# Scores and bias products over all 128 rows: a zero-padded key buffer and a selector of ones

## The chip, the cores and the metric

The kernel runs on one core of one Trainium2 chip. The metric is the time of one execution on the device in microseconds, the median of several runs. Engines are named as in the profile: PE is TensorE (its products), PEld its weight loads, DVE VectorE, ACT ScalarE, POOL GpSimd, SP SyncE, which issues the DMAs.

## What is computed

One layer of a decoder over x of 8 x 512 x 512 in three blocks, each with a residual and a LayerNorm behind it: an attention block (causal, linear in the keys, with cosine weights; 16 heads of 32) with its MLP, cross attention of 8 heads of 64 from the context to x, and a product with quantized rows. The two places that the change touches are the projections of the first block, with their biases,

```python
qkv = x @ qkv_w + qkv_b          # and at its end: output @ out_w + out_b
q, k, v = jnp.split(qkv, 3, axis=-1)
```

and the scores of the second, where a mask is laid over the keys of the context but not over those of x itself:

```python
kv = jnp.concatenate([xn @ W_kv, ln @ W_kv], axis=1)
...
sim = jnp.einsum("bhid,bhjd->bhij", qn, kn)
full_mask = jnp.pad(mask, ((0, 0), (0, nl)), constant_values=True)
sim = jnp.where(full_mask[:, None, None, :], sim, neg)
attn = jax.nn.softmax(sim.astype(jnp.float32), axis=-1)
```

## The kernel before

The program is four parts one after the other: `attention_phase`, `mlp_phase`, `projection_phase` (queries, keys and values of the cross attention, stored to DRAM) and `cross_phase`. Each runs over the 8 batch rows in a hardware loop. Every engine has its own instruction stream, written out by hand in an order that a list fixes, and semaphores tie them together. Nearly every float32 operand is split in a high and a low half (names ending in `_h` and `_l`), and a product of two such operands is three products, added up in one bank of PSUM (`three_products`, L127 to L129).

**Attention part.** One turn of the loop takes 16 heads. For a head h the order has its scores ("s", L710, on stacks of 96 rows), and two heads later its values ("o", L725). Between them stand the projections of the next heads' keys and queries ("k", "q": L667), of the last turn's output ("y": L676) and of the next turn's values ("v": L656), and transposes of the next x ("x", L650). A projection begins with its bias product: `biases` holds, in 128 rows of which four are in use, the value and output biases (high half in row 0, low half in row 32) and the query and key biases (rows 64 and 96); the bias product takes the 64 rows that it needs, against `ones`, 128 rows of ones. Twelve products of 128 rows follow on the same bank. POOL sets `ones` and other constants by memsets at the start (L383 to L391) before it takes its part of the first normalization (L397).

**Cross part.** A turn takes 8 heads; its first turn has no output work, the later ones also put through the output work of the batch row before ("y", "x", "z" and the normalizations between). A head m has eight steps k; each transposes a tile of the probabilities ("p", L1851), and, two steps late, multiplies it with the values ("o", L1860 and L1861). In four of the steps one tile of the next head's scores is made ("s", L1841 to L1844): 128 queries against 1024 keys, in two banks. `QS` holds the queries, its part 0 the high half in rows 0 to 63 and again in 64 to 127, its part 1 the low half in rows 0 to 63 and a one in row 64. `KS` holds the keys, high half in rows 0 to 63 and low half in rows 64 to 127. `KM` holds, for keys 512 to 1023 alone, the high half of the keys and in row 64 the mask row. For each tile of scores DVE finds the extreme (L1743), ACT takes the exponential (L1678); for each transposed tile ACT rounds it (L1688) and DVE makes the low half (L1749). PE's instruction stream in this place:

```python
pe.matmul(ps[:, b + 1, :], q[1][0:MASKED, :], KM[:, p, :], start=True, stop=False)
pe.matmul(ps[:, b, :], q[1][0:D2, :], KS[0:D2, p, 0:L], start=True, stop=False)
pe.matmul(ps[:, b + 1, :], q[0], KS[:, p, L:KV], start=False, stop=True)
pe.matmul(ps[:, b, :], q[0], KS[:, p, 0:L], start=False, stop=True).then_inc(full[b], 1)
```

MASKED is 96 and D2 is 64. The buffers of a head (index p) are loaded by five DMAs of SP (`load_qk`, L1546 to L1550) as soon as the head two before it has been scored (`scored`); the values follow (L1553). POOL's memsets of KM and QS (L1601 to L1605) come before the first loads. Two more chains of a turn are spoken of below: POOL quantizes the rows `XN` (L1647, L1651), which PE then transposes (L1884), and POOL's normalizations (L112, L119).

Of the kernel before, what the change touches and what calls it, by code (L numbers as in the profile page):

```python
# [5 lines left out]
F32 = mybir.dt.float32  # L6
# [125 lines left out]
def attention_phase(nc, sem, banks, x, qkv_w, qkv_b, out_w, out_b, norm1_w, ident_d, table_d, h_d):  # L132
# [46 lines left out]
    with ExitStack() as ctx:  # L179
        def sb(name, shape, dt=F32):  # L180
            return ctx.enter_context(nc.sbuf_tensor("a_" + name, shape, dt))
# [12 lines left out]
        biases = sb("biases", [P, 2 * E], F32R)  # L194
        ones = sb("ones", [P, L], F32R)
        eps_rows = sb("norm_eps", [P, 1])
        minus_half = sb("minus_half", [P, TT])
# [184 lines left out]
        def _(pool):  # L382
# [3 lines left out]
            for t in range(TT):  # L386
                pool.memset(V[:, t, :, 2, :].bitcast(F32), 1.0).then_inc(preset, 1)
                pool.memset(V_all[:, t, H1 // 2 * PAIR:H1 // 2 * PAIR + D1].bitcast(F32), 1.0).then_inc(preset, 1)
            pool.memset(ones[:, :].bitcast(F32), 1.0).then_inc(preset, 1)
            pool.memset(cT_h[:, :, :].bitcast(F32), 0.0).then_inc(preset, 1)  # L390
            pool.memset(cT_l[:, :, :].bitcast(F32), 0.0).then_inc(preset, 1)  # L391
            pool.wait_ge(preset, PRESET + 3)
            pool.sem_inc(c_ready, 1)
# [45 lines left out]
        def _(act):  # L439
# [30 lines left out]
            for s, (_, hi, _) in enumerate(pieces):  # L470
                act.wait_ge(w_loaded[s % 2], 16 * (s // 2 + 1))
                act.activation(hi, staged(s, hi), ACT.Copy).then_inc(w_rounded, 1)
            act.wait_ge(preset, PRESET + 3)
            for t in range(TT):
# [52 lines left out]
        def _(dve):  # L527
# [39 lines left out]
            for s, (_, hi, lo) in enumerate(pieces):  # L567
                dve.wait_ge(w_rounded, s + 1)
                dve.tensor_tensor(lo, staged(s, hi), hi.bitcast(F32), ALU.subtract).then_inc(w_split, 1)
            dve.wait_ge(preset, PRESET + 3)  # L570
            for t in range(TT):
# [71 lines left out]
        def _(pe):  # L643
# [9 lines left out]
            def project_values(t, b, emptied):  # L653
                pe.wait_ge(free[b], emptied)
                c, w = slice(t * P, (t + 1) * P), slice(2 * E, 3 * E)
                pe.matmul(bank[b][:, :], ones[0:2 * D1, 0:P], biases[0:2 * D1, 0:E], start=True, stop=False)  # L656
                for f in range(FT):
                    ins = three_products(pe, bank[b][:, :], (xT_h[:, f, c], xT_l[:, f, c]),
                                         (w_qkv_h[:, f, w], w_qkv_l[:, f, w]), False, f == FT - 1)
                ins.then_inc(full[b], 1)  # L660

            def project_keys(which, c, b, emptied):

                pe.wait_ge(free[b], emptied)
                first = "qk".index(which) * E + c % NC * P
                col = slice(first, first + P)
                pe.matmul(bank[b][:, :], biases[2 * D1:P, col], ones[2 * D1:P, :], start=True, stop=False)  # L667
                for f in range(FT):
                    ins = three_products(pe, bank[b][:, :], (w_qkv_h[:, f, col], w_qkv_l[:, f, col]),
                                         (xT_h[:, f, :], xT_l[:, f, :]), False, f == FT - 1)  # L670
                ins.then_inc(full[b], 1)

            def project_out(t, b, emptied):
                pe.wait_ge(free[b], emptied)
                c = slice(t * P, (t + 1) * P)
                pe.matmul(bank[b][:, :], ones[0:2 * D1, 0:P], biases[0:2 * D1, E:2 * E], start=True, stop=False)  # L676
                for f in range(FT):
                    ins = three_products(pe, bank[b][:, :], (cT_h[:, f, c], cT_l[:, f, c]),
                                         (w_out_h[:, f, :], w_out_l[:, f, :]), False, f == FT - 1)
                ins.then_inc(full[b], 1)  # L680
# [5 lines left out]
            pe.wait_ge(w_split, len(pieces))  # L686
            pe.wait_ge(preset, PRESET + 3)
            pe.wait_ge(b_ready, 2)
# [645 lines left out]
def cross_phase(nc, sem, banks, x1_d, mask_d, a, ident_d, q_d, k_d, v_d, rows_d, out_d):  # L1334
# [6 lines left out]
    HELD = ('y', 'x', 'z', 'i', 'o')  # L1341
    MASKED = D2 + 32

# [101 lines left out]
    with ExitStack() as ctx:  # L1445
# [19 lines left out]

        KM = sb("KM", [MASKED, 2, L], F32R)
        VS = sb("VS", [P, 2, KT, P], F32R)
# [74 lines left out]
        def _(sp):  # L1542
            def load_qk(b, h, p):
# [4 lines left out]
                sp.dma_start(KS[:, p, :].bitcast(F32), k_d[bass.ds(m * P, P), :]).then_inc(qk_loaded[p], 16)  # L1548
                sp.dma_start(KM[0:D2, p, :].bitcast(F32), k_d[bass.ds(m * P, D2), L:KV]).then_inc(qk_loaded[p], 16)
                sp.dma_start(KM[D2:D2 + 1, p, :].bitcast(F32), rows_d[bass.ds(b, 1), :]).then_inc(qk_loaded[p], 16)  # L1550

# [46 lines left out]
        def _(pool):  # L1598
            pool.memset(minus_half[:, :], -0.5).then_inc(preset, 1)
            pool.wait_ge(preset, 1)  # L1600
            pool.memset(KM[D2:MASKED, :, :].bitcast(F32), 0.0).then_inc(preset, 1)  # L1601
            pool.wait_ge(preset, 2)
            pool.memset(QS[D2:MASKED, :, 1, :].bitcast(F32), 0.0).then_inc(preset, 1)
            pool.wait_ge(preset, 3)
# [208 lines left out]
        def _(pe):  # L1813
# [12 lines left out]
            def turn(i, work):  # L1826
# [3 lines left out]
                for what, m, k in order:  # L1830
                    n = f"{what}{m}.{k}"
                    if what == "s":
# [7 lines left out]
                        q = [QS[:, p, part, k * P:(k + 1) * P] for part in range(2)]  # L1840
                        pe.matmul(ps[:, b + 1, :], q[1][0:MASKED, :], KM[:, p, :], start=True, stop=False)  # L1841
                        pe.matmul(ps[:, b, :], q[1][0:D2, :], KS[0:D2, p, 0:L], start=True, stop=False)  # L1842
                        pe.matmul(ps[:, b + 1, :], q[0], KS[:, p, L:KV], start=False, stop=True)  # L1843
# [121 lines left out]
```

## Time and profile before

| | us |
|---|---|
| median of 3 runs | 3663.2 |
| lowest, highest | 3662.78, 3666.97 |
| the profiled execution, on the device | 3678.37 |
| its span, first to last instruction | 3676.6 |

| engine | busy, share of the span |
|---|---|
| PE | 87% |
| PEld | 67% |
| DVE | 53% |
| ACT | 45% |
| POOL | 39% |

In the span the attention part ends near 930 us, the MLP part near 1720, the projection part near 2450 and the cross part at the end. A product's start is measured and its end is modelled, so that the pace of PE is read from one start to the next. Idle time that is ended by "issue" is time in which an engine waited for nothing that the profile shows. The granted clock is that of TensorE, as a share of 2.4 GHz; it has two levels, 1.2 and 2.4.

### The profile page before, as it was taken

How to read it: one execution, taken by the hardware profiler on the slowest of the kernel's cores; microseconds unless marked ns; L12 is line 12 of the kernel's file. 1: busy time of each engine (PE TensorE's matmuls, PEld its weight loads, DVE VectorE, ACT ScalarE, POOL GpSimd, SP SyncE). 2: the span in 40 equal slices, each digit the busy share in tenths (PEclk: the TensorE clock that was granted, in tenths of full speed). 3: DMA queues.
4: the chain of work that ended last, by engine and by line, in shares of the span. 5: the costliest groups of instructions: out<-in, count | busy, mean ns of one | idle time of the engine just before them, and what ended most of it. 6: DMA issues, size and time to landing. Idle time of an engine off the chain costs nothing. (4 is left out here: it accounts for less than half of the span.)

```text
span 3676.6 us, 46383 instructions
## 1 busy us (share of the span) xinstructions
PE 3202.6 (87%) x14332; PEld 2467.7 (67%) x14332; DVE 1937.2 (53%) x3186; ACT 1660.6 (45%) x2915; POOL 1436.5 (39%) x1095
## 2 busy tenths in 40 slices
PE   5989999888499999997788999938999999999993
PEld 3777777776388888886667777735666666666662
DVE  3565655565322222221555555536777787687772
ACT  2665665566211111111334334425666566566561
POOL 1676666666133333332333322330133233233244
PEclk9999999999799999998888888868999999999996
DMA  3333333333400000001156566564433333333331
GB/s 102 93 103 89 99 82 85 89 85 88 135 35 34 34 34 34 34 34 38 66 165 177 152 159 159 145 178 115 115 105 106 106 107 106 106 103 101 108 103 39
DMA packets 219981, 353.79 MB, mean 96 GB/s; under 512 B 27817, under 2 KB 95921, under 8 KB 219906
## 3 DMA queue, kind: packets, MB, share of 16 engines
q1 hardware_dynamic: 219906, 353.00, 33.0%
q8 instruction: 22, 0.36, 0.0%
q14 instruction: 53, 0.43, 0.0%
HBM read 191.28 MB, written 110.12 MB: 82 GB/s over the span
## 5 line engine op out<-in xcount | busy, mean ns | idle before, releaser
L423 POOL TENSOR_TENSOR a_pT_l<-a_pT,a_pT_h 128x512 fp32r<-128x512 f32 (+1 forms) x384 | 419.9, 1123 | 278.8 <-ACT a_pT_h L513 277.9
L1688 ACT ACTIVATE c_pT_h<-c_ps 128x512 fp32r<-128x512 f32 x512 | 302.0, 596 | 294.3 <-PE c_ps L1851 254.9
L1749 DVE TENSOR_TENSOR c_pT_l<-c_ps,c_pT_h 128x512 fp32r<-128x512 f32 x512 | 338.9, 681 | 95.7 <-ACT c_pT_h L1688 95.7
L1743 DVE TENSOR_REDUCE c_nmax<-c_ps 128x1 f32<-128x1024 f32 x260 | 315.9, 1215 | 91.5 <-PE c_ps L1844 91.1
L903 ACT ACTIVATE m_g_f<-m_bank,m_b 128x512 f32<-128x512 f32 x128 | 88.0, 688 | 571.3 <-PE m_bank L129 571.3
L939 DVE CAST m_g_h<-m_g_f 128x512 fp32r<-128x512 f32 x128 | 70.5, 555 | 515.0 <-ACT m_g_f L903 515.0
L1851 PE MATMUL c_ps<-c_ident,c_pr 128*128 128x128 f32 x2048 | 317.9, 279 | 13.4 <-DVE c_oT L1761 8.8
L857 POOL TENSOR_TENSOR m_g_l<-m_g_f,m_g_h 128x512 fp32r<-128x512 f32 x128 | 165.8, 1297 | 394.3 <-DVE m_g_h L939 394.3
L1851 PEld LDWEIGHTS c_ps<-c_ident,c_pr 128*128 128x128 f32 x2048 | 259.3, 144 | 84.9 <-issue 11.2
L1678 ACT ACTIVATE c_pr<-c_ps,c_nmax 128x1024 f32<-128x1024 f32 x260 | 289.6, 1114 | 47.3 <-DVE c_nmax L1743 45.9
L513 ACT ACTIVATE a_pT_h<-a_pT 128x512 fp32r<-128x512 f32 (+1 forms) x384 | 189.0, 550 | 262.0 <-PE a_bank L725 233.2
L1860 PE MATMUL c_ps<-c_pT_l,c_VS 128*128 128x512 f32 x512 | 232.9, 455 | 61.4 <-DVE c_pT_l L1749 54.5
L606 DVE TENSOR_TENSOR a_pT<-a_bank,a_table 128x512 f32<-128x512 f32 (+3 forms) x512 | 214.4, 481 | 30.7 <-PE a_bank L710 11.4
L1167 POOL TENSOR_TENSOR p_rms<-p_rms,p_minus_half 128x96 f32<-128x96 f32 x8 | 125.4, 15673 | 234.5 <-DVE p_rms L1266 234.5
L1861 PE MATMUL c_ps<-c_pT_h,c_VS 128*128 128x512 f32 x512 | 206.0, 402 | 0.0
L127 PE MATMUL m_bank<-m_w_h,m_g_l 128*128 128x512 f32 x512 | 203.2, 397 | 2.7 <-POOL m_g_l L857 2.7
L127 PE MATMUL m_bank<-m_xT_h,m_w_l 128*128 128x512 f32 x512 | 202.7, 396 | 1.6 <-DVE m_xT_l L927 1.6
L129 PE MATMUL m_bank<-m_xT_h,m_w_h 128*128 128x512 f32 x512 | 202.6, 396 | 0.0
L128 PE MATMUL m_bank<-m_w_l,m_g_h 128*128 128x512 f32 x512 | 202.6, 396 | 0.0
L128 PE MATMUL m_bank<-m_xT_l,m_w_h 128*128 128x512 f32 x512 | 202.5, 396 | 0.0
L129 PE MATMUL m_bank<-m_w_h,m_g_h 128*128 128x512 f32 x512 | 202.3, 395 | 0.0
L1860 PEld LDWEIGHTS c_ps<-c_pT_l,c_VS 128*128 128x128 f32 x512 | 98.4, 192 | 103.2 <-DVE c_pT_l L1749 85.5
(235 smaller groups left out, 7737.1 us busy)
## 6 DMA issues: line engine op xcount, KB each, us to landing
c_KS<-k_halves SPq DMA_DIRECT2D x67, 512.0 KB
c_VS<-v_halves SPq DMA_DIRECT2D x66, 512.0 KB, 4.2
v_halves<-p_V SPq DMA_DIRECT2D x8, 4096.0 KB, 12.8
c_QS<-q_halves SPq DMA_DIRECT2D x67, 256.0 KB
a_QS<-a_q_h SPq DMA_DIRECT2D x262, 64.0 KB, 2.0
a_KS<-a_k_h SPq DMA_DIRECT2D x262, 64.0 KB, 2.0
k_halves<-p_kT_h SPq DMA_DIRECT2D x16, 1024.0 KB, 12.6
k_halves<-p_kT_l SPq DMA_DIRECT2D x16, 1024.0 KB, 16.4
```

The lines of the kernel that those rows point to most:

```text
L127: pe.matmul(out, ll, rh, start=first, stop=False)
L128: pe.matmul(out, lh, rl, start=False, stop=False)
L129: return pe.matmul(out, lh, rh, start=False, stop=last)
L423: pool.tensor_tensor(pT_l[:, m % 2, piece(j)], pT[:, m % 2, piece(j)], pT_h[:, m % 2, piece(j)].bitcast(F32), ALU.subtract).then_inc(pl_re ...
L606: ins = dve.tensor_tensor(pT[:, m % 2, at:at + size], b[:, col:col + size], table[:, 0:size], ALU.mult)
L1678: act.activation(pr[:, m % 2, k, :], ps[:, b:b + 2, :].rearrange("p a k -> p (a k)"), ACT.Exp, bias=nmax[:, 0, at:at + 1], scale=-1.0, acc ...
L1688: act.activation(pT_h[:, (m * KT + k) % RING, :], bank[bank_of(n)], ACT.Copy).then_inc(ph_ready, 1)
L1743: dve.tensor_reduce(nmax[:, 0, at:at + 1], ps[:, b:b + 2, :].rearrange("p a k -> p (a k)"), AX, ALU.min)\
L1749: dve.tensor_tensor(pT_l[:, slot, :], bank[bank_of(n)], pT_h[:, slot, :].bitcast(F32), ALU.subtract)\
L1851: ins = pe.transpose(bank[b][:, t * P:(t + 1) * P], pr[:, m % 2, t, k * P:(k + 1) * P], ident[:, :])
L1860: pe.matmul(bank[7], v, pT_l[:, slot, :], start=k == 0, stop=False)
L1861: pe.matmul(bank[7], v, pT_h[:, slot, :], start=False, stop=k == KT - 1).then_inc(pv_done, 1)
```

## The change

The score products and the bias products all get 128 rows. `KM` becomes 128 rows of all 1024 keys: the high half of the keys in rows 0 to 63, the mask row in row 64 for keys 512 to 1023, zeros elsewhere; L1841 and L1842 both read it, against the whole of `q[1]`, whose rows 65 to 127 are zero. In the attention part the bias products take all 128 rows of `biases`, against `ones`, which now has zeros in rows 0 to 63 and ones below (queries and keys), or against a new tile `ones_top` with ones in rows 0 to 63 and zeros below (values and output). The number of products is unchanged.

```diff
+        ones_top = sb("ones_top", [P, P], F32R)
...
-            pool.memset(ones[:, :].bitcast(F32), 1.0).then_inc(preset, 1)
             pool.memset(cT_h[:, :, :].bitcast(F32), 0.0).then_inc(preset, 1)
             pool.memset(cT_l[:, :, :].bitcast(F32), 0.0).then_inc(preset, 1)
-            pool.wait_ge(preset, PRESET + 3)
+            pool.memset(ones[:, :].bitcast(F32), 0.0).then_inc(preset, 1)
+            pool.memset(ones_top[:, :].bitcast(F32), 0.0).then_inc(preset, 1)
+            pool.wait_ge(preset, PRESET + 4)
+            pool.memset(ones[2 * D1:P, :].bitcast(F32), 1.0).then_inc(preset, 1)
+            pool.wait_ge(preset, PRESET + 5)
+            pool.memset(ones_top[0:2 * D1, :].bitcast(F32), 1.0).then_inc(preset, 1)
+            pool.wait_ge(preset, PRESET + 6)
             pool.sem_inc(c_ready, 1)
...
-                pe.matmul(bank[b][:, :], ones[0:2 * D1, 0:P], biases[0:2 * D1, 0:E], start=True, stop=False)
+                pe.matmul(bank[b][:, :], ones_top[:, :], biases[:, 0:E], start=True, stop=False)
...
-                pe.matmul(bank[b][:, :], biases[2 * D1:P, col], ones[2 * D1:P, :], start=True, stop=False)
+                pe.matmul(bank[b][:, :], biases[:, col], ones[:, :], start=True, stop=False)
...
-                pe.matmul(bank[b][:, :], ones[0:2 * D1, 0:P], biases[0:2 * D1, E:2 * E], start=True, stop=False)
+                pe.matmul(bank[b][:, :], ones_top[:, :], biases[:, E:2 * E], start=True, stop=False)
...
-        KM = sb("KM", [MASKED, 2, L], F32R)
+        KM = sb("KM", [P, 2, KV], F32R)
...
-                sp.dma_start(KM[0:D2, p, :].bitcast(F32), k_d[bass.ds(m * P, D2), L:KV]).then_inc(qk_loaded[p], 16)
-                sp.dma_start(KM[D2:D2 + 1, p, :].bitcast(F32), rows_d[bass.ds(b, 1), :]).then_inc(qk_loaded[p], 16)
+                sp.dma_start(KM[0:D2, p, :].bitcast(F32), k_d[bass.ds(m * P, D2), :]).then_inc(qk_loaded[p], 16)
+                sp.dma_start(KM[D2:D2 + 1, p, L:KV].bitcast(F32), rows_d[bass.ds(b, 1), :]).then_inc(qk_loaded[p], 16)
...
-            pool.memset(KM[D2:MASKED, :, :].bitcast(F32), 0.0).then_inc(preset, 1)
+            pool.memset(KM[D2:P, :, :].bitcast(F32), 0.0).then_inc(preset, 1)
             pool.wait_ge(preset, 2)
-            pool.memset(QS[D2:MASKED, :, 1, :].bitcast(F32), 0.0).then_inc(preset, 1)
+            pool.memset(QS[D2:P, :, 1, :].bitcast(F32), 0.0).then_inc(preset, 1)
...
-                        pe.matmul(ps[:, b + 1, :], q[1][0:MASKED, :], KM[:, p, :], start=True, stop=False)
-                        pe.matmul(ps[:, b, :], q[1][0:D2, :], KS[0:D2, p, 0:L], start=True, stop=False)
+                        pe.matmul(ps[:, b + 1, :], q[1], KM[:, p, L:KV], start=True, stop=False)
+                        pe.matmul(ps[:, b, :], q[1], KM[:, p, 0:L], start=True, stop=False)
```

The waits of ACT, DVE and PE for `preset` count up to PRESET + 6 in place of PRESET + 3.

## Rows read from the trace of the kernel before

**Rows 1.** Stretches: busy us (and instructions) by engine, granted clock, DMA share, GB/s.
```profile
core 0: us, PE busy (x) PEld busy (x) DVE busy (x) ACT busy (x) POOL busy (x), PEclk, DMA share, GB/s
300.00:500.00 200.00, 183.23 (x807) 145.09 (x805) 116.80 (x189) 124.53 (x230) 129.56 (x115) 0.93 0.33 90
2000.00:2200.00 200.00, 176.58 (x761) 141.29 (x760) 116.00 (x207) 81.32 (x130) 66.90 (x29) 0.85 0.60 168
...
2611.00:3600.00 989.00, 913.06 (x4403) 658.13 (x4403) 737.07 (x1136) 598.39 (x1072) 339.60 (x251) 0.98 0.35 106
```

**Rows 2.** Waits, whole span: who waited for what, us in total, times, longest.
```profile
PEld c_ps L1842 <- issue: 66.4, 260, 0.7
PEld c_ps L1843 <- issue: 64.7, 260, 0.4
...
PEld a_bank L127 <- issue: 36.5, 140, 0.4
```

**Rows 3.** Timeline of one score tile: start, us, engine, instruction [idle before].
```profile
2801.95 0.48 PE L1841 MATMUL c_ps<-c_KM,c_QS 96*128 96x512 f32 x1
...
2802.36 0.49 PE L1842 MATMUL c_ps<-c_KS,c_QS 64*128 64x512 f32 x1
...
2802.78 0.50 PE L1843 MATMUL c_ps<-c_KS,c_QS 128*128 128x512 f32 x1
2802.89 0.19 PEld L1844 LDWEIGHTS c_ps<-c_KS,c_QS 128*128 128x128 f32 x1
...
2803.12 0.39 PE L1844 MATMUL c_ps<-c_KS,c_QS 128*128 128x512 f32 x1
...
2803.35 0.60 PE L1851 MATMUL c_ps<-c_ident,c_pr 128*128 128x128 f32 x4
...
2803.70 0.48 PE L1860 MATMUL c_ps<-c_pT_l,c_VS 128*128 128x512 f32 x1
...
2804.02 0.39 PE L1861 MATMUL c_ps<-c_pT_h,c_VS 128*128 128x512 f32 x1
```

**Rows 4.** Timeline of PE around one bias product of the attention part.
```profile
513.23 0.49 PE L667 MATMUL a_bank<-a_ones,a_biases 64*128 64x512 f32 x1
513.65 0.50 PE L127 MATMUL a_bank<-a_xT_h,a_w_qkv_l 128*128 128x512 f32 x1
513.99 0.40 PE L128 MATMUL a_bank<-a_xT_l,a_w_qkv_h 128*128 128x512 f32 x1
514.23 0.40 PE L129 MATMUL a_bank<-a_xT_h,a_w_qkv_h 128*128 128x512 f32 x1
```

**Rows 5.** Chain that ended last, by line: 2500:2611 (first), 2611:3600 (second).
```profile
by line: PE c_ps L1851 24.7%; PE c_ps L1843 13.1%; PE c_ps L1842 12.8%; PE c_ps L1860 10.5%; PE c_ps L1861 9.6%; ACT c_pr L1678 8.1%; PE c_ps L1844 7.2%; PE c_ps L1841 7.1%; ACT c_pT_h L1688 3.8%; issue 1.3%; PE c_ps L1867 1.2%; DVE c_nmax 
by line: issue 13.3%; PE c_ps L1851 11.3%; PE c_ps L1860 7.5%; PE c_ps L1861 6.2%; DVE c_nmax L1743 6.0%; PE c_ps L1842 5.4%; PE c_ps L1843 5.4%; PE c_ps L1895 5.3%; DVE c_pT_l L1749 5.2%; PE c_ps L1841 3.0%; PE c_ps L1844 3.0%; PE c_ps L12
```

**Rows 6.** Timeline of DVE in a head without output work.
```profile
2743.19 1.22 DVE L1743 TENSOR_REDUCE c_nmax<-c_ps 128x1 f32<-128x1024 f32 x1 [1.41 <-PE c_ps L1844]
...
2745.53 1.21 DVE L1743 TENSOR_REDUCE c_nmax<-c_ps 128x1 f32<-128x1024 f32 x1
...
2748.66 1.22 DVE L1743 TENSOR_REDUCE c_nmax<-c_ps 128x1 f32<-128x1024 f32 x1 [0.73 <-PE c_ps L1844]
```

**Rows 7.** Timeline: POOL's last quantizing instruction, PE's first transposes of XN.
```profile
2837.99 1.92 POOL L1651 TENSOR_SCALAR c_XN<-c_XN 128x512 f32<-128x512 f32 x1 [0.26 <-POOL c_XN L1647]
...
2840.13 0.60 PE L1884 MATMUL c_ps<-c_ident,c_XN 128*128 128x128 f32 x4
```

**Rows 8.** Timeline of PE: two of its waits in a turn of the attention part.
```profile
547.73 0.66 PE L650 MATMUL a_bank<-a_ident,a_X 128*128 128x128 f32 x4 [1.52 <-DVEq L556]
...
590.28 0.91 PE L725 MATMUL a_bank<-a_pT_l,a_V 128*128 128x512 f32 x4 [1.14 <-POOL a_pT_l L423]
```

**Rows 9.** Timeline: the openings of the attention part and of the cross part.
```profile
9.40 1.04 POOL L397 TENSOR_TENSOR a_rstd<-a_ms,a_minus_half 128x4 f32<-128x4 f32 x1 [2.46 <-DVE a_ms L533]
...
2489.13 0.76 PE L1841 MATMUL c_ps<-c_KM,c_QS 96*128 96x512 f32 x1 [4.82 <-DMA c_KM<-mask_rows]
```

**Rows 10.** DMA issues by line: times, KB each.
```profile
c_KM<-k_halves SPq DMA_DIRECT2D x67, 128.0 KB
```

More of the change, by code:

```diff
@@ L472, in _ @@
                 act.activation(hi, staged(s, hi), ACT.Copy).then_inc(w_rounded, 1)
-            act.wait_ge(preset, PRESET + 3)
+            act.wait_ge(preset, PRESET + 6)
             for t in range(TT):
@@ L569, in _ @@
                 dve.tensor_tensor(lo, staged(s, hi), hi.bitcast(F32), ALU.subtract).then_inc(w_split, 1)
-            dve.wait_ge(preset, PRESET + 3)
+            dve.wait_ge(preset, PRESET + 6)
             for t in range(TT):
@@ L686, in _ @@
             pe.wait_ge(w_split, len(pieces))
-            pe.wait_ge(preset, PRESET + 3)
+            pe.wait_ge(preset, PRESET + 6)
             pe.wait_ge(b_ready, 2)
@@ L1341, in cross_phase @@
     HELD = ('y', 'x', 'z', 'i', 'o')
-    MASKED = D2 + 32
     def value_step(at):
```

## The prediction

> **What bounds the kernel now.** I began with the table of stretches, which has each engine's busy time and the granted clock of TensorE [rows 1]. PE fills 183 of 200 us in a stretch of the attention part and 913 of the 989 us of the cross part's seven later turns, more than any other engine (DVE is next in the cross part, with 737). So PE's own pace sets most of the time, and the next question is where PE loses any. The view of waits, asked for the whole span, has three groups on PEld (the weight loads) that are ended by "issue", which means that nothing the profile shows held them up [rows 2]: the loads of L1842 and L1843, 260 times each, and of the first L127 behind a bias product of the attention part, 140 times, 0.25 us each.
>
> The timeline of one score tile shows what that is [rows 3]. PE's starts are 2801.95 (L1841, 96 rows), 2802.36 (L1842, 64 rows), 2802.78 and 2803.12 (L1843 and L1844, both 128 rows), and 2803.35 for what follows: 0.41, 0.42, 0.34 and 0.23 us, together 1.40. Where a product of 128 rows follows one of 128 rows, its weight load starts 0.11 us after the start of the product before (L1844's at 2802.89), beside that product's work. Where the number of rows changes (96 to 64, 64 to 128), load and product start together, so nothing was loaded ahead. The pair L1860, L1861 behind the four transposes is all on 128 rows: it takes 0.32 us for the first step, as the first load behind the transposes was not ahead either, and L1844 took 0.23 to the next. So a product of 128 x 512 costs 0.23 us in a stream of equal row counts, 0.32 to 0.34 when its own load was late, and 0.41 to 0.42 when its own load and the next one are late.
>
> The attention part has the same around its bias products of 64 rows [rows 4]: 513.23 (L667), 513.65, 513.99, 514.23: 0.42 and 0.34 us, then 0.24.
>
> **The change, part by part.** (1) Scores. All four products get 128 rows. The first still follows the transposes, whose next load is late in any case, so I give it 0.34, and the other three 0.23 each: 1.03 us in place of 1.40, 0.37 saved per tile. Over 260 tiles PE would be through 96 us of work earlier. What of it reaches the end is read from the chain of waits [rows 5]. In the 111 us of the first turn, which has no output work beside it, L1842 holds 12.8%, 14.2 us, which at 0.43 us each is all of its 32 tiles. In the 989 us after that it holds 5.4%, 53.4 us, 124 tiles of some 224, or 18 of 32 a turn. The other 14 a turn lie in stretches where DVE, ACT or POOL ends last, and I cost their gain at nothing.
>
> Two covers cut what the chain holds. DVE is the first. In a head without output work [rows 6] DVE starts a reduction at 2743.19 when PE's tile is there, has no idle time before the next at 2745.53, and idles 0.73 us ahead of that of 2748.66. The second tile of the four would thus come earlier to a DVE that is not free, and three of four gain. POOL is the second: in each turn it quantizes the rows XN while four tiles are scored, and its last instruction ends at 2837.99 + 1.92 = 2839.91; PE's transposes of XN (L1884) start at 2840.13 [rows 7]. PE can gain 0.2 us there, not 4 x 0.37. So a turn gains (18 - 4) x 0.75 x 0.37 + 0.2 = 4.1 us, seven turns 29; the first turn gains 32 x 0.75 x 0.37 = 9. Together 38. Bounds: every tile on the chain carries in full (157, times 0.37: 58 us), or DVE, ACT and POOL take so much that one tile in four on the chain counts (15 us). I stand between, since the idle times of DVE in [rows 6] are of the size of the saving.
>
> (2) Bias products. With 128 rows, 0.42 + 0.34 + 0.24 becomes 0.34 + 0.23 + 0.23, 0.20 us saved, if the scores in front (L710, 96 rows, which the change leaves alone) still make the bias product's own load late. There are 140 [rows 2]: 16 in each of 8 turns (four each of values, keys, queries and output), 8 before and 4 behind the loop. PE waits in a turn for others at few places [rows 8]: 1.52 us ahead of the transposes at 547.73, for DVE, which scales X at that time, and 1.14 us at 590.28, for POOL. I count the two bias products ahead of the first and the one ahead of the second as lost: 13 x 8 + 12 = 116 that carry, 116 x 0.20 = 23 us. Bounds: 12 us if POOL, which has 130 us of work in 200 [rows 1], limits more than half of them, and 31 if all 140 carry and the ones that follow a product of 128 rows save a little more.
>
> (3) The longer load. KM is loaded with 1024 columns in place of 512: 256 KB in place of 128 KB, 67 times [rows 10], some 8.6 MB in the 1100 us of the cross part, from which 106 GB/s are read or written already [rows 1]. A load goes out as soon as the head two before has been scored, a whole head (111/8 = 14 us or more) ahead of its use. On SP's queue the number of DMAs stays, and what stands behind KM there is the mask row and the load of V. PE waited for KM once, at the first tile [rows 9], where the loads are on the path. 128 KB at that stretch's rate is about 1 us; between 0 and 2, I take 1. Not shown before is a load of this size in the loop; it costs nothing as long as it lands within that lead.
>
> (4) POOL's memsets. In the attention part three more and smaller ones come ahead of the first power; POOL idled 2.46 us before it [rows 9], which covers three short memsets, none larger than that of `ones`. Cost 0; without that idle time it would be their own length, at most those 2.46 us, once. In the cross part the two longer memsets stand ahead of the first loads of keys, which also wait for the mask row to be stored, and the first tile's wait for KM ended with its mask row's DMA [rows 9]: 0.
>
> **The sum.** The profiled execution took 3678.4 us (span 3676.6). 23 + 38 - 1 = 60 us less makes 3618. It stands 15 us above the median of the runs, 3663.2, in which I expect the same 60 less: 3603 us.
>
> **The rivals.**
> - *All of it reaches the end.* DVE's and POOL's work shifts with PE's and takes nothing. Then the chain's tiles carry in full, 58 us, with 28 from the biases: 3578 us. Were even the tiles off the chain to carry (96 + 31) it would be 3536. Against the latter: those tiles lie where PE itself waits.
> - *DVE takes over.* DVE has 737 of 989 us of work in the cross part's later turns [rows 1], and a turn that gets shorter leaves it less idle time. With 15 us from the cross part and 12 from the biases: 3663 - 27 + 1 = 3637 us.
> - *The change does not do what it says*: the late loads have another cause than the number of rows (the buffer, the place in the group). Then only the load's 1 us is left: 3664. Against it: L1842, L1843 and the product behind each bias have nothing in common but a change of rows, and L1844, in the same place on the same banks, is on time.
> - *Slower through the clock.* In the projection part [rows 1] PE is busy 177 of 200 us, 88%, and the granted clock was 0.85, that is 30% of the stretch at 1.2 GHz and the rest at 2.4; in the cross part's later turns PE is busy 92% and the clock was 0.98. A faster PE waits more. Should the clock of the 989 us fall from 0.98 to 0.85, PE's share of the chain there, about 47% [rows 5], would take 1/0.85 - 1/0.98 = 16% longer: 73 us, 3676 us in all, slower than before. It decides at a clock of about 0.87. Against it: the stretches at the low level follow PE's waits, which in the cross part are short.
> - *Slower through the loads.* If a load never ran beside the product of the same rows, all four products of a tile would cost 0.42, 1.68 in place of 1.40; on the chain's 157 tiles that is 44 us, and 3707 us in all. Against it stands the load of L1844 in [rows 3], which ran 0.23 us ahead of its own product, beside one of the same 128 rows. The Trainium skill has this as a rule: "TensorE: Matmul & The Clock Gate", under "The mechanism" in its part on packing small matmuls, says that a weight load overlaps with products in flight only when the row group differs. By that rule this change would be a loss; the trace does not agree with it.
>
> **How the numbers follow.** The forecast, 3603 with 3585 to 3625 around it, has 0.60. All of it: 0.15, nearly all of that at 3570 to 3585. DVE takes over: 0.14. Not what it says: 0.05. Slower through the clock 0.04, through the loads 0.02. The range reaches from the first rival's time to the second's: 3575 to 3638. What a measurement of this kernel can tell from no change is about 0.2%, 7 us. Faster by more than that: 0.60 + 0.15 + 0.14 = 0.89. Within it: 0.05. Slower: 0.06.
>
> **What would show it.** In the changed kernel's waits the groups of L1842, L1843 and the L127 behind a bias should be gone from PEld's "issue", or moved to the product next behind a 96-row score (L710). A score tile should take about 1.03 us from L1841 to what follows, a bias product 0.34. DVE should wait less for L1844, and PE more for L1749 and L1756, in the turns of the cross part; the four tiles ahead of L1884 should end in a wait of PE for POOL. The first turn of the cross part should take some 9 us less than its 111, a later one some 4 us less. The forecast is wrong if the tile keeps 1.40 us, if the clock of the cross part falls clearly below 0.98, or if PE starts to wait for the DMA of KM inside the loop.

## The result and the profile after

| | before | after |
|---|---|---|
| median, us | 3663.76 (4 runs) | 3569.16 (4 runs) |
| lowest, highest | 3662.78, 3666.97 | 3567.05, 3578.9 |
| the profiled execution, span | 3676.6 | 3566.2 |

The ratio is 0.9746, with a 95% interval of 0.9726 to 0.9765: 94.6 us faster, where 60 were forecast, and 6 us below the range. Of the two mechanisms both were there; one had the wrong size, and the clock, which had no term, added to it.

The first thing to read is where the parts of the kernel begin. These are the first products of PE in the attention, MLP and cross parts, from the timelines (start, us, engine, instruction, idle before), first of the kernel before:

```profile
12.29 1.09 PE L650 MATMUL a_bank<-a_ident,a_X 128*128 128x128 f32 x4 [12.29 <-DVE a_X L538]
...
983.71 1.08 PE L966 MATMUL m_bank<-m_ident,m_HS 128*128 128x128 f32 x4 [47.93 <-DVE m_HS L923]
...
2480.18 1.09 PE L1820 MATMUL c_ps<-c_ident,c_pr 128*128 128x128 f32 x4 [50.18 <-DVE c_pr L1716]
```

and of the kernel after:

```profile
12.54 0.87 PE L656 MATMUL a_bank<-a_ident,a_X 128*128 128x128 f32 x3 [12.54 <-DVE a_X L544]
...
926.59 0.66 PE L972 MATMUL m_bank<-m_ident,m_HS 128*128 128x128 f32 x2 [47.51 <-DVE m_HS L929]
...
2408.92 1.30 PE L1825 MATMUL c_ps<-c_ident,c_pr 128*128 128x128 f32 x5 [50.54 <-DVE c_pr L1721]
```

From the first to the second: 971.4 us before, 914.1 after, 57 less. From the third to the span's end: 1196.4 and 1157.3, 39 less. Between lie the MLP and the projections, which the change doesn't touch: 1496.5 and 1482.3, 14 less. So these two profiles differ by 110 us, of which 57 + 39 = 96 lie in the parts that the change touches, and that is what the medians show; the 14 are looked into below (e4, e7).

The score tile of [rows 3], in the timeline of PE after:

```profile
2803.84 0.47 PE L1846 MATMUL c_ps<-c_KM,c_QS 128*128 128x512 f32 x1
2804.15 0.39 PE L1847 MATMUL c_ps<-c_KM,c_QS 128*128 128x512 f32 x1
2804.38 0.40 PE L1848 MATMUL c_ps<-c_KS,c_QS 128*128 128x512 f32 x1
2804.61 0.39 PE L1849 MATMUL c_ps<-c_KS,c_QS 128*128 128x512 f32 x1
2804.84 0.60 PE L1856 MATMUL c_ps<-c_ident,c_pr 128*128 128x128 f32 x4
```

0.31, 0.23, 0.23 and 0.23 us from start to start: 1.00 in place of 1.40. A bias product of the attention part, which answers to [rows 4], PE's row of it and of its neighbours first:

```profile
487.39 0.81 PE L716 MATMUL a_bank<-a_QS,a_KS 96*128 96x512 f32 x4
488.05 0.39 PE L673 MATMUL a_bank<-a_ones,a_biases 128*128 128x512 f32 x1
488.27 0.39 PE L127 MATMUL a_bank<-a_xT_h,a_w_qkv_l 128*128 128x512 f32 x1
488.50 0.39 PE L128 MATMUL a_bank<-a_xT_l,a_w_qkv_h 128*128 128x512 f32 x1
488.73 0.40 PE L129 MATMUL a_bank<-a_xT_h,a_w_qkv_h 128*128 128x512 f32 x1
```

and the weight loads of the same two products (PEld):

```profile
487.92 0.19 PEld L673 LDWEIGHTS a_bank<-a_ones,a_biases 128*128 128x128 f32 x1
488.05 0.19 PEld L127 LDWEIGHTS a_bank<-a_xT_h,a_w_qkv_l 128*128 128x128 f32 x1
```

0.22, 0.23 and 0.23 where [rows 4] has 0.42, 0.34 and 0.24. The bias product's own load starts at 487.92, 0.13 us ahead of its product, though the product in front (L716) has 96 rows.

The view of waits of the whole span has no group left of L1847 to L1849 or of L127 behind a bias on PEld's "issue" [rows 2], and of L1846 only the one wait of the opening; what it has of the cross part (who waited for what, us, times, longest), before and then after:

```profile
DVE c_nmax L1743 <- PE c_ps L1844: 91.1, 114, 6.2
...
PE c_ps L1860 <- DVE c_pT_l L1749: 54.5, 55, 1.9
```

```profile
PE c_ps L1865 <- DVE c_pT_l L1754: 77.8, 87, 1.9
...
DVE c_nmax L1748 <- PE c_ps L1849: 52.2, 70, 7.8
...
PE c_ps L1846 <- DMA c_KM<-mask_rows: 7.1, 1, 7.1
```

DVE waits 39 us less for scores, and PE waits 23 us more for DVE at this one line: a quicker PE, as forecast. Over all lines of the cross part behind its opening, PE's waits for DVE rose from 68.9 to 113.6 us. The stretches after, for [rows 1] (columns as there):

```profile
300.00:500.00 200.00, 177.79 (x846) 148.48 (x845) 122.78 (x207) 131.14 (x245) 139.24 (x124) 0.95 0.35 96
2000.00:2200.00 200.00, 174.84 (x802) 139.73 (x801) 112.31 (x193) 80.69 (x130) 80.27 (x29) 0.92 0.54 152
2600.00:3500.00 900.00, 787.16 (x4121) 616.97 (x4120) 686.49 (x1059) 547.01 (x985) 316.54 (x233) 0.98 0.43 116
```

The granted clock of the cross part stayed at 0.98.

### The profile page after: what moved, and what is told of

The parts are those of the page before. It is cut to its first block and busy times, and to the rows that moved or that the text cites. A ratio compares the mean times of both kernels' runs of the same rounds, so it can differ in the third digit from the quotient of the medians.

```text
span 3566.2 us, 46330 instructions
## 1 busy us (share of the span) xinstructions
PE 3019.3 (85%) x14332; PEld 2428.3 (68%) x14332; DVE 1928.5 (54%) x3186; ACT 1656.1 (46%) x2915; POOL 1439.6 (40%) x1098
## 5 line engine op out<-in xcount | busy, mean ns | idle before, releaser
L127 PE MATMUL m_bank<-m_w_h,m_g_l 128*128 128x512 f32 x512 | 203.2, 397 | 2.7 <-POOL m_g_l L863 2.7
L127 PE MATMUL m_bank<-m_xT_h,m_w_l 128*128 128x512 f32 x512 | 204.0, 398 | 1.6 <-DVE m_xT_l L933 1.6
## 6 DMA issues: line engine op xcount, KB each, us to landing
v_halves<-p_V SPq DMA_DIRECT2D x8, 4096.0 KB, 12.8
```

Source lines behind the costliest of these rows:

```text
L127: pe.matmul(out, ll, rh, start=first, stop=False)
```

## The experiments

In the table a part's length goes from its first product on PE to its last, the cross part's to the end of the span. A turn of the cross part is taken from the fourth tile of one head to that of the same head a turn later. "Head" is the mean length, fourth tile to fourth tile, of the six heads in which ACT comes round its loop, and "ACT" is ACT's idle time there that is ended by "issue" (the group of `c_pT_h` in the view of waits, six gaps in all). All times are us; kernels of one group ran beside each other, and the ratio is to the kernel before run beside them.

| kernel | median | ratio, 95% | attention | projection | cross | head | ACT |
|---|---|---|---|---|---|---|---|
| before | 3663.76 | | 923.1 | 670.4 | 1196.4 | 17.5 | 23.6 |
| after | 3569.16 | 0.9726–0.9765 | 866.1 | 653.1 | 1157.3 | 18.1 | 29.4 |
| e1_bias_only | 3614.66 | 0.9828–0.989 | 868.6 | 654.8 | 1199.4 | 17.6 | 24.5 |
| e2_scores_only | 3626.06 | 0.9859–0.9934 | 928.3 | 653.9 | 1150.7 | 18.0 | 28.7 |
| e3_rows96 | 3575.5 | 0.9699–0.9765 | 887.3 | 653.0 | 1161.0 | 18.4 | 28.4 |
| e4_before_again | 3663.07 | one run | 924.8 | 654.5 | 1195.8 | 17.4 | 23.2 |
| e5_half_load | 3565.68 | 0.9665–0.9734 | 868.1 | 654.4 | 1154.5 | 18.0 | 26.9 |
| e6_stacks128 | 3575.48 | 0.9687–0.9753 | 865.9 | 654.2 | 1164.1 | 18.7 | 30.4 |
| e7_after_again | 3582.4 | 0.9685–0.9762 | 867.2 | 670.4 | 1165.8 | 19.0 | 29.8 |
| e8_load_only | 3677.63 | 0.9993–1.0034 | 921.9 | 654.7 | 1202.3 | 18.8 | 29.4 |
| e9_late_loads | 3556.7 | 0.9648–0.9727 | 868.7 | 654.6 | 1136.8 | 14.9 | 12.9 |
| e10_after_third | 3572.52 | 0.9725–0.9767 | 865.2 | 653.2 | 1161.5 | 18.3 | 28.4 |
| e11_late_again | 3552.24 | 0.9662–0.9696 | 870.8 | 654.2 | 1138.5 | 14.9 | 13.0 |

**The two halves of the change.** The theory after the first profile was that a bias place saves 0.40 us in place of 0.20 and that all 140 places carry it, 56 us; the rival was that the bias products give what was forecast and that the rest comes from another place, as the shorter projection part suggested. e1 is the kernel before with the attention part of after:

```diff
-                pe.matmul(bank[b][:, :], ones[0:2 * D1, 0:P], biases[0:2 * D1, 0:E], start=True, stop=False)
+                pe.matmul(bank[b][:, :], ones_top[:, :], biases[:, 0:E], start=True, stop=False)
...
```

> The bias products alone are on 128 rows; the cross part is that of the kernel before. Theory A (going from the 96 rows of the scores to 128 costs nothing, only 64 rows are a case of their own): every one of the 140 places saves 0.40 us, 0.26 + 0.43 + 0.34 + 0.235 becoming 0.17 + 0.235 + 0.23 + 0.23, 56 us in all, and all of it reaches the end: 3608 us, a turn of the attention part 98 to 99 us in place of 105. Theory B (the term of the forecast, 0.20 us a place, is right, and what the attention part gained beyond it came from the granted clock): 23 to 28 us, 3636 to 3641 us, a turn about 102.

It took 3614.66 us, 52.9 less than the 3667.52 of the kernel before beside it (40 to 63 by the interval), and the attention part is 54.5 us shorter. This is the first theory's number; 23 us lie outside the interval. But the granted clock, which the second theory of the expectation names, has a part in that number. These are the seven turns of the attention part from the first score product of a turn to that of the next, together, first in the kernel before and then in the one after (columns as in [rows 1]):

```profile
76.06:812.50 736.44, 667.77 (x2913) 527.31 (x2913) 428.77 (x706) 450.53 (x840) 478.92 (x426) 0.93 0.33 91
```

```profile
73.67:764.62 690.95, 612.46 (x2912) 512.25 (x2913) 422.57 (x706) 450.27 (x839) 479.69 (x426) 0.95 0.36 97
```

That is some 106 us at 1.2 GHz before and 72 after. Single turns of the same clock, again before and then after, differ by less than these do on the mean:

```profile
709.49:812.50 103.01, 93.38 (x417) 73.70 (x416) 61.32 (x101) 64.33 (x120) 68.64 (x61) 0.95 0.33 92
```

```profile
567.93:666.45 98.52, 87.73 (x417) 73.21 (x416) 60.46 (x101) 64.36 (x120) 68.72 (x61) 0.95 0.35 96
```

Turns behind the first with 10.2 us at 1.2 GHz take 102.9 to 103.4 us in the four traces with the old bias products (before, e2, e4, e8) and 98.0 to 98.9 in the nine with the new ones: 4.6 us a turn, 36 in eight turns, and at most 5 more for the 12 products outside the loop. So some 41 of the 57 us are there at an equal clock, and the other 15 or so go with less time at 1.2 GHz: 106 to 120 us over the seven turns in the old four, 68 to 75 in eight of the new nine. e3, below, is the ninth, with 126. Why the shorter turns mostly have the higher clock is open.

e2 is the other half, the cross part of after with the attention part of before:

```diff
-        KM = sb("KM", [MASKED, 2, L], F32R)
+        KM = sb("KM", [P, 2, KV], F32R)
...
-                        pe.matmul(ps[:, b + 1, :], q[1][0:MASKED, :], KM[:, p, :], start=True, stop=False)
-                        pe.matmul(ps[:, b, :], q[1][0:D2, :], KS[0:D2, p, 0:L], start=True, stop=False)
+                        pe.matmul(ps[:, b + 1, :], q[1], KM[:, p, L:KV], start=True, stop=False)
+                        pe.matmul(ps[:, b, :], q[1], KM[:, p, 0:L], start=True, stop=False)
```

> The score products alone are on 128 rows; the attention part is that of the kernel before. Theory A: the cross part gives what the forecast said, 38 us, 3626 us, a tile of scores 1.03 us from its first start to what follows, a later turn of the cross part 4 us shorter. Theory B (the bias products give 23 to 28 us and the rest of the 94 is from the scores): 3593 to 3598 us. If the loads of twice the size cost something in the loop, some heads at the start of a turn come later than in the kernel before.

3626.06 us, 41.5 less than beside it. The two halves add up: 52.9 + 41.5 = 94.4 (each within some 12 to 14 us, by their intervals).

**Is it the number of rows, or any change of it?** The prediction held that 96 to 128 rows is a change like 64 to 128. e3 is the kernel after with 96 rows in the value and output bias products and in the first two products of a tile:

```diff
...
-                        pe.matmul(ps[:, b + 1, :], q[1], KM[:, p, L:KV], start=True, stop=False)
-                        pe.matmul(ps[:, b, :], q[1], KM[:, p, 0:L], start=True, stop=False)
+                        pe.matmul(ps[:, b + 1, :], q[1][0:96, :], KM[0:96, p, L:KV], start=True, stop=False)
+                        pe.matmul(ps[:, b, :], q[1][0:96, :], KM[0:96, p, 0:L], start=True, stop=False)
```

> As the changed kernel, but the bias products of values and output and the first two score products take 96 of the 128 rows. Theory A (96 and 128 rows are one case for the weight loads): the time of the changed kernel, 3569 us within 0.2%, with no late load at the third score product. Theory C (any change of the number of rows makes a load late): the third score product starts 0.42 us after the second and the fourth 0.34 after the third, 0.3 us a tile lost and as much behind 72 bias products: 3600 to 3620 us.

3575.5 us, and the timeline of PE shows a tile of it:

```profile
2803.52 0.48 PE L1846 MATMUL c_ps<-c_KM,c_QS 96*128 96x512 f32 x1
2803.84 0.39 PE L1847 MATMUL c_ps<-c_KM,c_QS 96*128 96x512 f32 x1
2804.06 0.40 PE L1848 MATMUL c_ps<-c_KS,c_QS 128*128 128x512 f32 x1
2804.30 0.40 PE L1849 MATMUL c_ps<-c_KS,c_QS 128*128 128x512 f32 x1
2804.53 0.39 PE L1865 MATMUL c_ps<-c_pT_l,c_VS 128*128 128x512 f32 x1
```

0.32, 0.22, 0.24, 0.23: 1.01 us with a change from 128 to 96 rows and back. So in the loading of weights 96 and 128 rows are one case, and 64 is another. Its profiled attention part, 887.3, is longer than that of after because five of its turns are 102.4 us long in place of 98.8, with some 20 us at the low granted clock in place of 10; the medians of the two agree, and no other execution of e3 has a trace, so whether the rows have a part in that is open.

The same from the other side is e6: the attention scores (L716, 96 rows in after) take 128, over 32 rows of zeros.

```diff
...
-                                ins = pe.matmul(bank[bank_of(s)][:, col:col + size], KS[0:PARTS * D1, slot(m), t * P:(t + 1) * P],
-                                                QS[0:PARTS * D1, slot(m), t * P:L], start=True, stop=True)
+                                ins = pe.matmul(bank[bank_of(s)][:, col:col + size], KS[:, slot(m), t * P:(t + 1) * P],
+                                                QS[:, slot(m), t * P:L], start=True, stop=True)
```

> As the changed kernel, but the scores of the attention part, on stacks of 96 rows, take all 128, with 32 rows of zeros set once at the start. Theory A (96 and 128 rows are one case): no change, the time of the changed kernel within 0.2%, and 0.17 us from the last score to the bias product as there. Theory C (a change of rows costs something wherever it stands): 0.05 to 0.2 us at some 250 places where scores and products of 128 rows meet, 12 to 50 us faster than the changed kernel.

3575.48 us, with an attention part of 865.9 against 866.1: nothing was left to win in front of the bias products.

**The 14 us of the parts that nobody changed.** e4 is the kernel before once more and e7 the kernel after.

> The kernel before, unchanged, profiled once more. Its projection part took 81.9 us a turn in the first profile, at a granted clock of 0.85, and 79 to 81 us in the changed kernel, at 0.92, though the change does not touch it. Theory A (the stretches at the low clock fall differently from one execution to the next): this execution can have turns of 79 to 81 us too, and the whole then takes about 3663 us in place of 3678. Theory B (the change somehow speeds that part): 81.9 us a turn again.

> The changed kernel, unchanged, beside the two others on one chip: 3569 us within 0.3%, its projection part 79 to 81 us a turn, its attention part 98 to 99 us a turn where the granted clock is as in its first profile, and about 102 where more of a turn falls to the low level.

The projection part, in the table of stretches: the kernel before as first profiled, and then e4, the same kernel:

```profile
1800.00:2400.00 600.00, 545.36 (x2356) 437.10 (x2355) 319.59 (x564) 236.25 (x379) 204.00 (x71) 0.88 0.54 147
```

```profile
1800.00:2400.00 600.00, 535.70 (x2427) 428.30 (x2426) 329.58 (x582) 239.74 (x384) 209.01 (x72) 0.93 0.54 147
```

The granted clock was 0.88 in one execution and 0.93 in the other, and the second got through 71 more products. In the first all seven turns of this part take 81.9 us, with 20.5 of them at 1.2 GHz; in e4 they take 79.1 to 80.7, with 10 to 14 at that level. The kernel after has both kinds as well: 79.1 to 80.7 in its first profile, and seven turns of 81.9 in e7, with the clock at 0.88 again. That is 16 us on the whole time, by execution and not by kernel. The times have a spread of that size too: single executions of the kernel before lay between 3658.46 and 3686.94 us beside the experiments.

**The longer load.** The prediction gave KM's load 1 us at the opening and nothing in the loop. But the head in which ACT comes round did not get shorter after the change: 18.1 us on the mean against 17.5, while the same head of the second turn, which has no such gap, went from 16.2 to 14.6. ACT idles there, with nothing shown that it waits for. e8 is the kernel before with KM and its load as in after, and the products as before; e5 is the kernel after with KM loaded for keys 512 to 1023 alone, as long a load as before; it leaves the low half of the queries times the first 512 keys out of the scores.

```diff
...
-                sp.dma_start(KM[0:D2, p, :].bitcast(F32), k_d[bass.ds(m * P, D2), L:KV]).then_inc(qk_loaded[p], 16)
+                sp.dma_start(KM[0:D2, p, :].bitcast(F32), k_d[bass.ds(m * P, D2), :]).then_inc(qk_loaded[p], 16)
...
-                        pe.matmul(ps[:, b + 1, :], q[1][0:MASKED, :], KM[:, p, :], start=True, stop=False)
+                        pe.matmul(ps[:, b + 1, :], q[1][0:MASKED, :], KM[:, p, L:KV], start=True, stop=False)
```

> The kernel before with nothing changed but KM's buffer and its load, which take all 1024 keys; the products are those of the kernel before. Theory A (the longer load costs nothing in the loop): the time of the kernel before within 0.2%, a cross part of 1196 us, ACT's unexplained idle time at the start of a turn 3.7 to 4.2 us. Theory B (it collides with what the engines fetch at the end of a turn): that idle time at 4.4 to 5.5 us and the cross part 3 to 10 us longer.

```diff
-                sp.dma_start(KM[0:D2, p, :].bitcast(F32), k_d[bass.ds(m * P, D2), :]).then_inc(qk_loaded[p], 16)
+                sp.dma_start(KM[0:D2, p, L:KV].bitcast(F32), k_d[bass.ds(m * P, D2), L:KV]).then_inc(qk_loaded[p], 16)
...
```

> As the changed kernel, but KM is loaded for keys 512 to 1023 alone, as before the change, and the rows of its other half are set to zero once at the start, so that the low half of the queries times the first 512 keys is left out of the scores. Every product and wait stays. Theory A (the loads of twice the size cost nothing in the loop): the time of the changed kernel within 0.2%, the first head of a later turn of the cross part 16.7 to 19.4 us and ACT's unexplained idle time at the start of a turn 4.0 to 5.8 us, as there. Theory B (the longer load collides with what the engines need at the start of a turn): that idle time is back at 3.8 to 4.2 us and the first head at 16.5 to 17.5, the cross part 5 to 10 us shorter.

With the products of before, the longer load lengthens the cross part from between 1195.8 and 1199.4 (three profiles: before, e4, e1) to 1202.3, by 3 to 6 us, and ACT's idle time at its loop's end by 5 to 6 (views of waits, the kernel before and then e8):

```profile
ACT c_pT_h L1688 <- issue: 23.6, 6, 4.2
```

```profile
ACT c_pT_h L1688 <- issue: 29.4, 6, 5.4
```

In the whole time it is within the measurement (0.9993 to 1.0034). With the products of after, the shorter load (e5, 3565.68 us; its interval overlaps that of e7 beside it) takes the idle time from between 28.4 and 30.4 (after, e2, e3, e6, e7, e10) to 26.9; its cross part, 1154.5, lies among those of these six, 1150.7 to 1165.8, and the head stays at 18.0. So in the idle time, as far as one trace each of e5 and e8 can tell, the load's size is a part of it, and the quicker products bring some of it with either load. What they have in common is a turn's last loads, which are in flight when ACT comes round. In the timelines of the kernel after, ACT and SP:

```profile
2801.33 0.59 ACT L1697 ACTIVATE c_o_low<-c_ps 64x512 f32<-64x512 f32 x1 [1.54 <-PE c_ps L1866]
2806.41 1.09 ACT L1693 ACTIVATE c_pT_h<-c_ps 128x512 fp32r<-128x512 f32 x2 [4.48 <-issue]
```

```profile
2801.03 0.47 SPq L1554 DMA_DIRECT2D c_KM<-k_halves  x1
2801.59 0.39 SPq L1555 DMA_DIRECT2D c_KM<-mask_rows  x1
2802.18 0.38 SPq L1558 DMA_DIRECT2D c_VS<-v_halves  x1
```

e9 tests that. It is the kernel after with these last loads of a turn issued in the next turn instead, once the first transposes there have freed their bank:

```diff
+                if work is not first:
+                    row = i if work is steady else 0
+                    if work is steady:
+                        sp.wait_ge(free[bank_of("p0.0")], count("p0.0", i) + 1)
...
+                    load_qk(row, 2, 0)
+                    load_v(row, 1, 1)
...
+                    if what in "so" and m == (H2 if what == "s" else H2 - 1):
+                        continue
```

> As the changed kernel, but the last loads of a turn (queries, keys and KM of the next turn's head 2, values of its head 1) are issued in the next turn, after DVE is through with that turn's first transposed tile, and so behind the point where the engines go back to the loop's start. Theory B (the loads in flight make ACT's idle time at the start of a turn, 4.0 to 5.8 us, longer than it has to be): 1 to 3 us a turn less there, the first head of a turn 15 to 17 us in place of 16.7 to 20, the cross part 10 to 20 us shorter, 3550 to 3560 us in a run that is otherwise as the changed kernel's. Theory A (that idle time is the price of the loop's end, whatever the DMAs do): 4 to 5.8 us again and no gain, or a loss where PE waits for the late loads.

3556.7 us; ACT's gaps fall to about 2.2 us each, and the heads to 14.9 us. In its timelines ACT is at work again before the first of the loads goes out:

```profile
2800.39 0.59 ACT L1708 ACTIVATE c_o_low<-c_ps 64x512 f32<-64x512 f32 x1 [1.55 <-PE c_ps L1877]
2803.16 1.09 ACT L1704 ACTIVATE c_pT_h<-c_ps 128x512 fp32r<-128x512 f32 x2 [2.17 <-issue]
```

```profile
2804.69 0.50 SPq L1551 DMA_DIRECT2D c_QS<-q_halves  x1
```

The cross part is 1136.8 us long, 20.5 less than in after, and the heads explain it: 6 x (18.1 - 14.9) = 19. As the interval still touched that of the kernel after, both were run again beside each other:

> The changed kernel, unedited, timed beside the version with late loads on one chip. Both theories: 3568 to 3583 us, as in its two earlier comparisons (3569.16 and 3582.4), and a cross part of 1157 to 1166 us.

> The version in which a turn's last loads are issued in the next turn, again, beside the changed kernel. If ACT's idle time at the head of a turn is a cost of the loads in flight there, this is 12 to 27 us under the changed kernel of the same comparison (the cross part was 1136.8 us long against 1157.3 and 1165.8). If the earlier 3556.7 was only a good draw of stretches at the low clock, the two agree within 5 us, and the cross parts too.

3572.52 and 3552.24 us: 20 us faster than the kernel after, 3.2% faster than the kernel before (0.9662 to 0.9696), with heads of 14.9 us and 13.0 us of idle time again. This version beats both.

What holds ACT up is in the view of DMA, which has the packets that bring instructions as a kind of their own. In each of the six gaps of all 13 traces lies exactly one such packet, of queue 14. In the kernel after's gap shown above (2801.93 to 2806.41) the view of 2801.93:2804.10 has data packets alone, and that of 2804.10:2804.30 has the packet (packets, MB, share of 16 engines):

```profile
q1 hardware_dynamic: 167, 0.56, 93.2%
```

```profile
q14 instruction: 1, 0.01, 19.9%
```

In that of e9 (2800.99 to 2803.16) it is there within the first half us, in 2800.99:2801.50, and no data moves beside it:

```profile
q14 instruction: 1, 0.01, 6.0%
```

From the gap's start to this packet's it is 2.05 us on the mean in the kernel before, 2.8 in e8 and after, 2.4 in e5, and 0.4 in e9 and e11; from the packet's start to ACT's next instruction it is 1.7 to 2.7 us in every trace. So the loads of a turn's end hold back a fetch of instructions, and ACT goes on when that is through. The view doesn't say whose instructions they are; that they are ACT's is read from their place in every gap.

## Why the prediction was wrong, and where it was right

**Step 2, the bias products, is the term that failed: 23 us forecast, 57 measured.** The failed sentence is that the bias product saves 0.20 us "if the scores in front (L710, 96 rows, which the change leaves alone) still make the bias product's own load late". It read [rows 3] as saying that nothing is loaded ahead where the number of rows changes, from 96 to 64 and from 64 to 128. Every late load at such a change had a product of 64 rows on one side; that was the narrower reading. The trace of before could have told the two apart, for it has both changes between 128 and 96 rows, in the attention part (PE, and then PEld):

```profile
479.00 0.81 PE L710 MATMUL a_bank<-a_QS,a_KS 96*128 96x512 f32 x4
479.65 0.56 PE L725 MATMUL a_bank<-a_pT_l,a_V 128*128 128x512 f32 x2
```

```profile
478.88 0.72 PEld L710 LDWEIGHTS a_bank<-a_QS,a_KS 96*128 96x128 f32 x4
479.53 0.55 PEld L725 LDWEIGHTS a_bank<-a_pT_l,a_V 128*128 128x128 f32 x3
```

Each load starts 0.12 us ahead of its product, from 128 rows (L725, in front) to 96 and from 96 to 128; the step from L725 to L710 stands there 104 times and the one back from L710 to L725 8 times, all in time. e3 and the load at 487.92 show the same. The Trainium skill has what fits: "TensorEngine Tiling (Array Packing)" lists row configurations of 128, 64 and 32 rows, and its key properties say that a change of tiling mode drains the engine. Taken as 96 rows counting with 128, these runs agree with it: here 0.40 us go each time a 64-row product stands between others.

The second half of the step was a count: 116 of 140 carry, as PE waits for DVE and POOL at two places of a turn [rows 8]. Medians of start to start over all places give 0.26 + 0.43 + 0.34 before and 0.17 + 0.23 + 0.23 after at the keys and queries, so 0.40 saved, and 140 x 0.40 = 56 that PE saves at these places. Not all of it reached the end: over the whole part PE's waits grew by 12 us, from 124.7 to 137.1 (view of waits). Of the two places that the step names, one stayed (12.1 and 11.7 us, ahead of the transposes, for DVE's queue) and one grew (9.1 to 12.3, for POOL); the step leaves out that PE also waited 21.1 us at L667 and 18.2 at L650 for DVE's a_xT_l, and 15.4 at L710. What is left, 44, is close to 116 x 0.40 = 46, so the count was about right. The other 13 of the 57 us go with the clock, 0.93 before and 0.95 after (e1 has the working at equal clock, 41 and 15), and the step put nothing there. Of the 34 us missing, then, 23 are the size (116 x 0.20) and the rest is the clock, less 2 that the waits took. With 56 in place of 23 the forecast's sum gives 3570, against 3569.16 measured; that is luck, as what the waits took the clock gave back.

**Step 1, the scores, 38 us forecast.** The size of a tile was right (1.03, measured 1.00). The later turns went from 139.3 to 135.3 us on the mean, 4.0 each where 4.1 stood; the first from 112.1 to 100.7, 11.4 where 9 stood. But the 4.0 is the difference of two errors. DVE's factor of 0.75 was not borne out: without it and with the measured sizes, 14 tiles x 0.40 + 0.17 is 5.8 a turn, and what ACT's return took back, (18.1 - 14.6) - (17.5 - 16.2) = 2.2 in six of seven turns, or 1.9 a turn, brings that to 3.9. That working is from the rows; no run isolates DVE's share. In e9, where the return takes 14.9 - 14.6 = 0.3 in place of 1.3, it gives 6.6, and the later turns are 6.4 shorter than before (132.9). DVE does take its part: PE saves 260 x 0.39 = 101 us in the tiles, 39 arrive, and PE's waits for DVE grew by 45; by this working that is in the tiles that were costed at nothing. In the first turn 11.4 of 32 x 0.40 = 12.8 arrived, though DVE now takes a good share of the chain that ended last (by line, 2428:2528 after, beside [rows 5], where DVE's L1743 comes after 1.2%):

```profile
by line: PE c_ps L1856 19.4%; DVE c_nmax L1748 15.0%; PE c_ps L1865 9.4%; DVE c_pT_l L1754 9.0%; PE c_ps L1866 7.5%; PE c_ps L1849 6.2%; PE c_ps L1846 5.8%; PE c_ps L1848 5.7%; PE c_ps L1847 5.7%; ACT c_pr L1683 5.6%; issue 2.8%; ACT c_pT_h
```

The cap by POOL held. In the timelines of POOL and PE after, for [rows 7]:

```profile
2747.54 1.92 POOL L1656 TENSOR_SCALAR c_XN<-c_XN 128x512 f32<-128x512 f32 x1 [0.20 <-POOL c_XN L1652]
```

```profile
2749.52 0.66 PE L1889 MATMUL c_ps<-c_ident,c_XN 128*128 128x128 f32 x4
```

POOL ends at 2749.46 and PE starts 0.06 us later, in each of the six turns between; before it was 0.22 to 0.24.

**Step 3, the load.** At the opening PE waits 7.1 us for KM's mask row in place of 4.8 [rows 9], 2.3 more in these two profiles; over all traces it is 3.9 to 4.8 with the short load (four) and 5.0 to 7.1 with the long one (nine), 1.4 more on the mean where 1 was forecast. In the loop PE never waits for KM, as forecast, but "it costs nothing as long as it lands within that lead" was wrong as far as the profiles go: with the products of before the load lengthens the cross part by 3 to 6 us (e8), through an engine that doesn't read it.

**Step 4, the memsets.** The attention part's first product starts 0.25 us later. Right.

**The rivals.** "All of it reaches the end" is nearest in time (3578), but for another reason: its scores gave 58 us where 39 came, its biases 28 where 57 came. DVE does not take over. The clock of the cross part stayed at 0.98, and that of the attention part rose. The loads of equal rows ran ahead, L1844's by 0.23 us [rows 3]. The Trainium skill's rule in "TensorE: Matmul & The Clock Gate", "The mechanism", that a weight load overlaps only where the row group differs, does not hold in these runs. The forecast's own error was a range whose low end took the bias term at 31 at most: the bound came from the same reading as the value.

## What to carry to other kernels

In this kernel's streams of products of 128 or 96 rows (512 columns), a product of 64 rows costs 0.40 us more than one padded with zeros to 128; 96 need no padding. Before a case is taken as missing, look for it in the whole trace. When a bound is taken for a term, take it from the other reading of the rows and not from the same one with other counts. When a corrected sum meets the measured time, look whether two terms cancel: compare stretches of the same clock, and the waits of the whole part. After a stage got quicker, look at the idle time of engines at the end of their loops: loads that used to be out of the way there may not be any more, and moving them (20 us here) can be worth as much as a part of the change.

## What the runs showed of the hardware

- 96 rows and 128 are one case for loading weights ahead, and 64 is another: 1.01 us a tile with 96, 96, 128, 128 rows (e3), 1.40 with 96, 64, 128, 128 [rows 3]. In the kernel before, loads at changes between 128 and 96 rows start 0.12 us ahead of their product (479.00 and 479.65).
- ACT's return to the head of its loop costs 2.2 us of idle time on the mean where it comes ahead of a turn's last loads (e9), 3.9 where it comes behind those of before, 4.9 with the longer one. A packet of instructions lies in every such gap, and it starts 0.4 to 0.7 us into it without these loads and 1.7 to 4.6 us with them.
- A turn of the attention part of the same work takes 97.1 us with 6.8 us at 1.2 GHz, 98.6 with 10.2 and 102.4 with 20.5 (means over the kernels with the new bias products).
- Untouched code can differ by 16 us from one execution to the next: the projection part's seven turns took 81.9 us each, at a granted clock of 0.88, or 79.1 to 80.7 at 0.93, in both kernels. A part that a change doesn't touch is to be compared before its profile is used to explain the change.
